# Layer 2 of a four-layer network: where and in what pieces the weights' rests are subtracted

## The diff under test

In `NormaliseSplit` the subtraction for the first weights moves from GpSimd, where it follows the normalisation's small work, to VectorE, behind its last tile. In `experts` GpSimd makes each weight rest in two instructions of 384 columns each in place of one of 768; the semaphore is raised by the second.

```diff
@@ NormaliseSplit
-    def gpsimd(self, pool):
-        Normalise.gpsimd(self, pool)
         w = self.w
-        pool.wait_ge(w.hi_ready, B)
-        pool.tensor_tensor(w.parts.lo[:, 0, :], w.raw[:, 0, :], w.parts.hi[:, 0, :].bitcast(F32), ALU.subtract
-                           ).then_inc(w.split, B)
+        dve.wait_ge(w.hi_ready, B)
+        dve.tensor_tensor(w.parts.lo[:, 0, :], w.raw[:, 0, :], w.parts.hi[:, 0, :].bitcast(F32), ALU.subtract
+                          ).then_inc(w.split, B)
@@ experts
     def rest_of_weights(pool, slot, p, n):
-        cols = slice(p * PIECE, (p + 1) * PIECE)
+
         pool.wait_ge(w_hi, n)
-        pool.tensor_tensor(w.lo[:, slot, cols], w_raw[:, slot, cols], w.hi[:, slot, cols].bitcast(F32),
-                           ALU.subtract).then_inc(w_split, 1)
+        for half in range(2):
+            cols = slice(p * PIECE + half * (PIECE // 2), p * PIECE + (half + 1) * (PIECE // 2))
+            ins = pool.tensor_tensor(w.lo[:, slot, cols], w_raw[:, slot, cols], w.hi[:, slot, cols].bitcast(F32),
+                                     ALU.subtract)
+        ins.then_inc(w_split, 1)
```

## The computation

```python
# layer 2, linear attention: the products that the touched weights serve (16 heads)
q, k, v = to_heads(xn @ Wq, 64), to_heads(xn @ Wk, 64), to_heads(xn @ Wv, 128)
s = jnp.clip(to_heads(xn @ Ws, 64), -32.0, 32.0)
g = (xn @ Wg).reshape(b, t, 16, 128)
...
# layer 2, experts
def expert_ffn(x, wg, wu, wd):
    h = jax.nn.silu(x @ wg) * (x @ wu) / SCALING
    return h @ wd
for e in range(NR):          # 7 routed experts, and one shared
    combined = combined + w[..., e:e + 1] * expert_ffn(x, r_gate[e], r_up[e], r_down[e])
return shared + combined
```

## The kernel as it stood

| what | us |
| --- | --- |
| median of 3 runs (2206.0 to 2212.1) | 2206.7 |
| the profiled execution | 2206.3 |
| its span in the trace | 2204.7 |
| TensorE busy (86%) | 1895.9 |
| VectorE busy (63%) | 1397.6 |
| ScalarE busy (33%) | 717.4 |
| GpSimd busy (28%) | 610.6 |

### Its profile

One profiled execution on the slowest core, in us unless ns is written; L12 is line 12 of the kernel. 1 busy time (PEld: TensorE's weight loads), 2 busy tenths in 40 slices (PEclk: granted clock), 3 DMA queues, 4 the chain that ended last, 5 costly groups with the idle time before them and its releaser, 6 DMA issues. The chain is left out here.

```text
span 2204.7 us, 35290 instructions
## 1 busy us (share of the span) xinstructions
PE 1895.9 (86%) x13120; PEld 1481.8 (67%) x13120; DVE 1397.6 (63%) x2992; ACT 717.4 (33%) x1282; POOL 610.6 (28%) x577
## 2 busy tenths in 40 slices
PE   6753569953999999999999997989888987989995
PEld 2232357742899999999999996455566875756663
DVE  4578445548777777777777776566656775533334
ACT  2223424422333333333333333135544224222221
POOL 0224735541121221212122212623232104401111
PEclk9975679985999999999999998989998995999998
DMA  9309434434000000000000100000002006111114
GB/s 327 118 24 280 142 115 152 151 125 136 1 1 23 6 18 22 1 23 1 23 1 23 32 1 1 1 1 2 1 1 60 18 14 235 59 37 46 46 47 134
DMA packets 100640, 134.96 MB, mean 61 GB/s; under 512 B 11616, under 2 KB 73981, under 8 KB 99969
## 3 DMA queue, kind: packets, MB, share of 16 engines
q1 hardware_dynamic: 89344, 102.16, 14.7%
q0 software_dynamic: 11136, 30.62, 3.9%
HBM read 81.94 MB, written 50.81 MB: 60 GB/s over the span
## 5 line engine op out<-in xcount | busy, mean ns | idle before, releaser
L1092 POOL TENSOR_TENSOR a_rstd<-a_ms,consts 128x8 f32<-128x8 f32 x32 | 52.3, 1635 | 382.6 <-DVE a_ms L1448 382.6
L110 PE MATMUL a_ring<-a_w_hi,l_xnT_hi 128*128 128x256 f32 x512 | 155.2, 303 | 0.0
L110 PE MATMUL a_ring<-a_w_hi,l_xnT_lo 128*128 128x256 f32 x512 | 144.6, 282 | 0.0
L110 PE MATMUL a_ring<-a_w_lo,l_xnT_hi 128*128 128x256 f32 x512 | 144.5, 282 | 0.0
L2432 POOL DMA_INDIRECT l_slots_in<-xn,f_row_of x96 | 102.7, 1070 | 78.6 <-DVE f_row_of L2729 38.2
L2957 POOL DMA_INDIRECT l_pairs_out<-f_yb,f_to_row x96 | 96.3, 1003 | 95.4 <-ACT f_yb L2932 68.1
L1206 PE MATMUL a_pab<-a_w_o,a_oT 128*128 128x256 f32 x512 | 118.6, 386 | 2.4 <-ACT a_oT L1340 2.4
L1403 DVE RECIPROCAL a_rT<-a_rT 128x256 f32<-128x256 f32 x64 | 111.4, 1743 | 0.0
L1447 DVE TENSOR_REDUCE a_ms<-a_on 128x8 f32<-128x1024 f32 x32 | 39.0, 1220 | 109.6 <-ACT a_on L1361 109.6
L1206 PEld LDWEIGHTS a_pab<-a_w_o,a_oT 128*128 128x128 f32 x512 | 99.9, 200 | 12.8 <-ACT a_oT L1340 3.2
L1082 POOL TENSOR_TENSOR a_wt<-a_ex,a_r_tok 128x512 f32<-128x512 f32 x32 | 40.7, 1272 | 242.7 <-ACT a_ex L1352 242.7
(11 more groups left out here) (495 smaller groups left out, 5312.8 us busy)
## 6 DMA issues: line engine op xcount, KB each, us to landing
l_slots_in<-l_zeros SPq DMA_DIRECT2D x4, 3120.0 KB, 22.6
f_xb<-l_slots_in SPq DMA_DIRECT2D x11, 1040.0 KB, 5.9
f_gate_up_w<-l_pairs_out SPq DMA_DIRECT2D x16, 512.0 KB, 8.8
l_slots_in<-l_zeros SPq DMA_DIRECT2D x4, 1300.0 KB, 15.7
f_xb<-l_slots_in SPq DMA_DIRECT2D x40, 130.0 KB, 2.1
f_down_w<-L_ffn_w_down_dram SPq DMA_DIRECT2D x1, 4096.0 KB
f_gate_w<-L_ffn_w_dram SPq DMA_DIRECT2D x2, 2048.0 KB, 10.9
f_up_w<-L_ffn_w_dram SPq DMA_DIRECT2D x2, 2048.0 KB, 19.5
```

The costliest lines, as they stand in the source:

```text
L110: ins = pe.matmul(out, a, b, start=start and k == 0, stop=stop and k == 2, **kw)
L1092: pool.tensor_tensor(rstd[:], ms[:], core.consts[:, C_HALF:C_HALF + 8], ALU.pow).then_inc(s["rstd_ready"], 1)
```

## On the chip

New time over old: 0.9957, so close to no change.

The changed kernel takes 2197.7 us (median of 7 runs, 2197.0 to 2202.1); the kernel before, run beside it, 2207.8 us (7 runs, 2203.8 to 2212.7). The ratio is 0.9957 with a 95% interval of 0.9943 to 0.9971: 6.4 to 12.6 us off.

What follows compares the result with a forecast made beforehand. VectorE's chain was taken to end the normalisation and TensorE to limit the experts, with little VectorE slack. Sum: 2206.7 - 1.2 (normalisation) - 4.5 (TensorE's waits) + 0.2 (first expert's rest) = 2201.2 us, range 2199.0 to 2207.0 us.

Steps and rivals of the forecast that it cites:

- In the normalisation VectorE loses 3.2 us to GpSimd's subtraction and pays 2.0 us to do it itself: Layer 2's linear attention normalisation: row scaling back from 3.60 to 0.40 us, subtraction on VectorE's path 2.0 us, net 1.2 won.
- VectorE gets in after the first half: Layer 2's experts: with halves of 1.04 us each, VectorE's stall at the hidden rest falls from 1.63 to about 0.9 us.
- 4.5 of the 5.8 us that TensorE waits come back: Layer 2's experts: TensorE waits 5.8 us in 8 waits for the late weighing; some 4.5 us expected back.
- The first expert's rest takes 0.24 us longer: Start of layer 2's experts: no expert ahead hides the first weight rest, so halves cost 0.24 us, 0.2 in the sum.
- a gain over 0.3% was given 0.27: Whole kernel: about 7 us at most to be won; faster by over 0.3% 0.27, within 0.3% 0.69, slower 0.04.

## Looking back

### Why the prediction was right in its mechanism and too narrow in its range

The main cause of the shorter time is GpSimd's weight rest in the experts. Uncut, it kept VectorE's hidden rest for 2.31 us instead of 0.68, and TensorE then waited for the weighing behind it. In halves the hidden rest takes 1.48 us, and VectorE's spare time in a step covers that; an expert takes 16.73 us instead of 17.57, and 6 x 0.84 = 5.0 us are gone between the first and the last weighing (129.0 to 124.0 us). With the halves alone the kernel took 2200.5 us against 2207.8.

**In the normalisation VectorE loses 3.2 us to GpSimd's subtraction and pays 2.0 us to do it itself.** Right: the stalled row scaling went from 3.60 to 0.40 us, the subtraction took 2.02 us on VectorE, and the stage became 1.26 us shorter where 1.2 was forecast. With this subtraction moved and the experts' rests uncut the kernel took 2205.9 us, a ratio of 0.9990 (0.9981 to 0.9999). The Trainium skill, in "SBUF — State Buffer", section "Who interferes with whom", states that a VectorE instruction in a two-port mode (which `tensor_scalar` can enter) is blocked for the whole of a GpSimd instruction that started first, that one with two SBUF inputs is too where GpSimd reads SBUF, and that one with a single SBUF input outside those modes isn't. The traces agree: the row scaling (whose mode no row shows) took 3.60 us and the hidden rest (both inputs in SBUF) 2.31 us beside GpSimd, while the weighing, which reads PSUM, kept its 1.65 us for four.

**VectorE gets in after the first half.** Right, and shown: its stall fell from 1.63 to 0.80 us (0.9 was forecast). It follows the length of the piece that VectorE meets: the hidden rest took 2.04 us with 640 columns first, 1.48 with 384, 1.20 with 256 and 0.93 with 128, where 640 columns follow. With 640 columns first an expert took 17.28 us, and the kernel 2204.9 us; with the same pieces in the other order 16.71 us and 2200.4 us.

**4.5 of the 5.8 us that TensorE waits come back.** This term was mis-sized, at its base. Two of the eight waits, 2.2 us, lie at the end of the stage and have nothing to do with the rests; they are there after the change too. The other six are listed at 0.60 us each, 3.6 us in all, but each rest delayed the next expert by 0.84 us, as a wait also undoes the overlap of two products that follow each other (starts 0.99 us apart instead of 0.22). The stage's time is given by the distance from one expert to the next, and the gain by six such delays: 5.0 us. That 4.5 lies near 5.0 is luck: it counted waits that the rests do not cause, and priced the others too low. That three pieces shorten the stall to 0.5 us and leave an expert at 16.72 us shows that nothing more was there.

**The first expert's rest takes 0.24 us longer.** It took 1.94 instead of 1.80 us, 0.14 us longer, and TensorE's wait for it was listed at 5.6 us instead of 5.2. From the stage's first instruction to the first weighing it became shorter all the same, 25.9 instead of 27.1 us, while the granted clock rose from 0.50 to 1.00, its upper level, some 2.5 us earlier (0.84 on average from 15.5 to 18.0 us into the stage before, 0.85 from 13.0 to 15.5 us after). With the rests uncut and the first weights' rest on VectorE it was 26.2 us, so most of that is not the halves' doing (one execution of each kernel).

**The range began at 2199.0 us, and a gain over 0.3% was given 0.27, "as the most to be won is about 7 us".** This step failed: neither the sum nor the range had a term for the granted clock of the runs. The stages gave 6.3 us, which was within that bound and would have led from 2207.8 to 2201.5 us, but the medians differ by 10.2 us; the other 3.8 us were found in no stage that was touched. A median carries the granted clock of its own runs: at 0.924 to 0.926 the changed kernel took 2197.3 us and the kernel before, at 0.924 and 0.925, 2204.0 us; but 5 of the 7 runs of the one were at that clock, and only 10 of 38 of the other. At like clock the difference was thus 6.7 us (4.8 us at 0.920), about what the stages gave. Why more of the changed kernel's runs had the high clock stays open. The range took the effect's uncertainty and left out the runs' own, although the three times of before already lay 6 us apart.

### What to carry to other kernels

A GpSimd subtraction on SBUF data cost VectorE 1.63 us of its own 1.84 beside a subtraction with two SBUF inputs, and 3.2 us of its 3.97 beside a row scaling. Where such a stall reaches the path, cut the GpSimd instruction so that the stall from the piece that VectorE meets fits into VectorE's spare time, the small piece first if the cut is uneven; more pieces brought nothing here (16.72 us an expert with three). Price such a stall by the distance from one repeat of the loop to the next with and without it (17.57 and 16.73 us), not by the sum of the listed waits (0.60 us each), and compare small gains run by run at like granted clock.

### What had not been expected of the hardware

VectorE, once waiting, gets in ahead of a GpSimd instruction that is queued directly behind the running one, and GpSimd then waits in its turn: two halves took 2.43 us beside a hidden rest and 1.94 us without. And one kernel, unchanged, took 2203.1 to 2213.0 us in 38 runs on two chips (2203.9 to 2213.0 on the one, 2203.1 to 2211.7 on the other), with mean granted clocks from 0.925 down to 0.915. A stretch of layer 1 with the same code in all took 100.2 us at a granted clock of 0.64 and 105.1 us at 0.54.
